# Second attention: score pairs in groups of three, products in groups of up to two, and three GpSimd operations on VectorE

### What does this kernel compute?

```python
b, n, e = x.shape                       # 4, 4096, 128
qkv = (x @ W_qkv + b_qkv).reshape(b, n, H, D, 3)
qkv = jnp.transpose(qkv, (4, 0, 2, 1, 3))
q, k, v = (qkv[0], qkv[1], qkv[2])
scores = jnp.einsum('bhnd,bhmd->bhnm', q, k) * scale
att = jax.nn.softmax(scores, axis=-1)
out = jnp.einsum('bhnm,bhmd->bhnd', att, v)
out = jnp.transpose(out, (0, 2, 1, 3)).reshape(b, n, e)
return out @ W_proj + b_proj
...
t = t + attention(layernorm(t))
t = t + top2_of_8_experts(layernorm(t))
```

### What was edited?

TensorE's order in a chunk is counted in places: 64 score pairs and the extra place of projection and queries. After every three places come at most two products, and where fewer than two products are ready, group sums may take the room. A product follows its scores by at least a group. The division, the low part of the queries and the addition of the projection go from GpSimd to VectorE, after its additions of key tiles 9 and 15.

```diff
-INVERT_AT, EXTRA_AT, STATS_AT = [3, 4, 5, 6], 13, 22
+INVERT_AT, DIVIDE_AT, EXTRA_AT, STATS_AT = [3, 4, 5, 6], 9, 13, 22
-SUM_LAG = 2
 SLOTS = 3
 PAIRS1 = 2 * T
+PLACES1 = PAIRS1 + 1
...
-                for c in range(J):
-                    if c != FIRST:
-                        pool.wait_ge(s_acc1, b * J + c)
-                        pool.wait_ge(s_dc, (b * J + c) * 4)
-                        pool.tensor_tensor(work[:, 1, :], work[:, 2, :], work[:, 0, :], ALU.mult).then_inc(s_o1, 1)
-                    pool.wait_ge(s_xe, b * J + c + 1)
-                    pool.sem_inc(s_none, 1)
-                    if c != LAST:
-                        pool.tensor_tensor(lo[:, :], work[:, 2, :], hi[:, :].bitcast(F32), ALU.subtract).then_inc(s_qlo, 1)
-                    if c != FIRST:
-                        t = xt[:, CT * (c - 1):CT * c, :]
-                        pool.tensor_tensor(t, t, work[:, 3, :].rearrange("p (t c) -> p t c", c=P),
-                                           ALU.add).then_inc(s_t1, 1)
...
+                def divide1(c):
+
+                    dve.wait_ge(s_acc1, b * J + c + 1)
+                    dve.wait_ge(s_dc, (b * J + c) * 4 + 4)
+                    dve.tensor_tensor(work[:, 1, :], work[:, 2, :], work[:, 0, :], ALU.mult).then_inc(s_o1, 1)
+
+                def use_extra(c):
+
+                    dve.wait_ge(s_xe, b * J + c + 1)
+                    dve.sem_inc(s_none, 1)
+                    if c != LAST:
+                        dve.tensor_tensor(lo[:, :], work[:, 2, :], hi[:, :].bitcast(F32), ALU.subtract).then_inc(s_qlo, 1)
+                    if c != FIRST:
+                        t = xt[:, CT * (c - 1):CT * c, :]
+                        dve.tensor_tensor(t, t, work[:, 3, :].rearrange("p (t c) -> p t c", c=P),
+                                          ALU.add).then_inc(s_t1, 1)
...
                             if kt in INVERT_AT:
                                 invert1(c - 1, INVERT_AT.index(kt))
+                            elif kt == DIVIDE_AT:
+                                divide1(c - 1)
                             elif kt == STATS_AT:
                                 stats1(c - 1)
+                        if kt == EXTRA_AT + 2:
+                            use_extra(c)
...
-                    for kt in range(T):
-                        if c == FIRST and kt in (0, T // 2):
-                            pe.wait_ge(s_kst[2 * kt // T], b * 384 + 384)
-                        scores1(c, kt, 0)
-                        scores1(c, kt, 1)
-                        if kt == EXTRA_AT:
+                    used, summed, done = 0, 0, 0
+                    for place in range(PLACES1):
+                        if place == 2 * EXTRA_AT + 2:
                             slot_free(extra_slot(c))
                             if c != FIRST:
                                 project1(c - 1, bank_of(extra_slot(c)))
                             if c != LAST:
                                 mm(ps[:, bank_of(extra_slot(c)) + 1, :], ws(0), xhT[:, CH * (c + 1):CH * (c + 2)],
                                    start=True, stop=True).then_inc(s_qp, 1)
-                        if kt < 2 and c != FIRST:
-                            values1(c - 1, T + kt - 2)
-                        elif kt == SUM_LAG and c != FIRST:
+                        else:
+                            pair = place - (place > 2 * EXTRA_AT + 2)
+                            if c == FIRST and pair in (0, PAIRS1 // 2):
+                                pe.wait_ge(s_kst[2 * pair // PAIRS1], b * 384 + 384)
+                            scores1(c, pair // 2, pair % 2)
+                        if place % SLOTS != SLOTS - 1 and place != PLACES1 - 1:
+                            continue
+                        if place == SLOTS - 1 and c != FIRST:
+                            values1(c - 1, T - 2)
+                            values1(c - 1, T - 1)
+                        if place == 2 * SLOTS - 1 and c != FIRST:
                             sums1(c - 1, GROUPS1 - 1)
-                        elif kt == 3:
-                            values1(c, 0)
-                            values1(c, 1)
-                        elif kt > 3:
-                            values1(c, kt - 2)
-                        if kt - SUM_LAG in GROUP_AT[1:]:
-                            sums1(c, GROUP_AT.index(kt - SUM_LAG) - 1)
+                        if place < 3 * SLOTS - 1:
+                            continue
+                        ready = min(place - SLOTS - (place - SLOTS > 2 * EXTRA_AT + 2) + 1, PAIRS1 - 4) // 2
+                        room = 2 if place < PLACES1 - 1 else T
+                        while room and used < ready:
+                            values1(c, used)
+                            used += 1
+                            room -= 1
+                            if used - 2 in GROUP_AT[1:]:
+                                summed += 1
+                        if room and summed > done:
+                            sums1(c, done)
+                            done += 1
```

More of the change, by code:

```diff
@@ L992, in _ @@
                     invert1(LAST, k)
-                dve.wait_ge(s_acc1, b * J + J)
-                dve.wait_ge(s_dc, (b * J + LAST) * 4 + 4)
-                dve.tensor_tensor(work[:, 1, :], work[:, 2, :], work[:, 0, :], ALU.mult).then_inc(s_o1, 1)
+                divide1(LAST)
                 dve.wait_ge(s_pr, b * J + J)
```

### What did one profiled run look like?

The page is one execution under the profiler, slowest core; times in us unless marked ns, Lnnn a source line. Parts: engine busy times, 40 slices in busy tenths (PEclk is TensorE's granted clock), DMA queues, the critical chain, the costliest instruction groups (busy, mean ns, idle before and its releaser), DMA issues.

```text
span 4774.8 us, 64582 instructions
## 1 busy us (share of the span) xinstructions
PE 4322.5 (91%) x20768; PEld 1922.2 (40%) x20768; DVE 3291.2 (69%) x3874; ACT 2701.1 (57%) x3296; POOL 599.0 (13%) x367
## 2 busy tenths in 40 slices
PE   6997999997899799999789979999978997999997
PEld 3443433334344333333434433333343443333334
DVE  1355889996236589999613658999861465899986
ACT  1124788883113488888311338888831134888873
POOL 1002011012100200100310020011030002001103
PEclk9999999997999999999799999999979998999997
DMA  1002000001000200000100020000010002000000
GB/s 48 0 1 45 22 14 14 8 8 44 7 1 1 57 16 9 14 8 8 46 5 1 1 60 14 8 14 8 7 49 3 1 1 60 14 8 14 13 3 18
DMA packets 75799, 80.60 MB, mean 17 GB/s; under 512 B 12688, under 2 KB 56880, under 8 KB 75440
## 3 DMA queue, kind: packets, MB, share of 16 engines
q1 hardware_dynamic: 75440, 76.07, 6.7%
HBM read 17.30 MB, written 8.39 MB: 5 GB/s over the span
## 4 chain that ended last, share of the span: by engine, by line
PE 85%; DVE 7%; issue 3%; SPq 3%; ACT 1%; POOL 0%; DMA 0%; DVEq 0%; ACTq 0%; POOLq 0%
PE ps L1352 24%; PE ps L1362 21%; PE ps L1158 11%; PE ps L1126 6%; PE ps L1484 5%; PE ps L1372 3%; PE ps L1219 3%; PE ps L1184 3%; PE ps L1206 2%; SPq L440 2%; DVE mx L792 1%; DVE work L871 1%; PE ps L1461 1%; PE ps L1302 1%; PE ps L1142 1%
## 5 line engine op out<-in xcount | busy, mean ns | idle before, releaser
L680 ACT ACTIVATE prob<-ps 128x1024 f32<-128x1024 f32 x2048 | 1986.1, 1024 | 405.7 <-PE ps L1352 405.7
L982 DVE TENSOR_TENSOR psums<-psums,prob 128x2048 f32<-128x2048 f32 x704 | 1633.0, 2320 | 44.8 <-ACT prob L680 28.0
L1352 PE MATMUL ps<-qst,kst 97*128 97x512 f32 x4096 | 1234.8, 424 | 22.8 <-DMA qst<-hi 22.8
L1362 PE MATMUL ps<-prob,v 128*32 128x512 f32 x8192 | 1086.0, 604 | 11.7 <-issue 7.7
L1352 PEld LDWEIGHTS ps<-qst,kst 97*128 97x128 f32 x4096 | 696.2, 189 | 964.4 <-ACT prob L680 802.7
L618 ACT ACTIVATE prob<-ps 128x1024 f32<-128x1024 f32 x288 | 289.0, 1024 | 506.1 <-PE ps L1206 505.3
L1158 PE MATMUL ps<-c,w 128*128 128x512 f32 x1152 | 560.5, 606 | 5.0 <-DVE k L766 5.0
L978 DVE TENSOR_TENSOR psums<-prob 128x2048 f32<-128x2048 f32 x160 | 404.0, 2525 | 206.0 <-ACT prob L680 206.0
L792 DVE TENSOR_REDUCE mx<-ps 128x1 f32<-128x512 f32 x448 | 302.5, 690 | 164.7 <-PE ps L1184 162.6
L1184 PE MATMUL ps<-k,q 128*128 128x512 f32 (+2 forms) x576 | 344.0, 613 | 31.7 <-DVE mx L792 20.1
L1362 PEld LDWEIGHTS ps<-prob,v 128*32 128x32 f32 x8192 | 165.2, 108 | 409.1 <-issue 370.9
(11 more groups left out here) (154 smaller groups left out, 3260.2 us busy)
## 6 DMA issues: line engine op xcount, KB each, us to landing
kst<-prob SPq DMA_DIRECT2D x192, 128.0 KB, 2.4
qst<-hi SPq DMA_DIRECT2D x256, 64.0 KB, 2.0
prob<-in_x SPq DMA_DIRECT2D x16, 512.0 KB, 6.1
qst<-lo SPq DMA_DIRECT2D x128, 64.0 KB, 2.0
out<-work SPq DMA_DIRECT2D x32, 256.0 KB, 2.3
w<-in_L_conv_W SPq DMA_DIRECT2D x4, 1152.0 KB, 9.1
w<-in_L_conv_W SPq DMA_DIRECT2D x4, 576.0 KB, 7.6
ew<-in_L_ffn_expert_w SPq DMA_DIRECT2D x1, 512.0 KB
```

Of the source, the lines that this page charges most:

```text
L680: act.activation(prob[:, kt % RING, 2 * h2:2 * h2 + 2, :], ps[:, bank:bank + 2, :], ACT.Exp, scale=float(P) ** -0.5).then_inc(s_e1, 1)
L982: dve.tensor_tensor(group, group, prob[:, kt % RING, :, :], ALU.add).then_inc(s_sum, 1)
L1352: last = mm(ps[:, bank + i, :], kst[0:97, h, P * kt:P * kt + P], qst[0:97, c % 2, h, :], start=True, stop=True)
L1362: last = mm(ps[D * h:D * h + D, 6, :], v1[:, kt, D * h:D * h + D], prob[:, kt % RING, h, :], start=(kt == 0), stop=(kt == T - 1))
```

### How fast was the old version?

| | before |
|---|---|
| time, median of 3 runs | 4768.68 us (4767.32 to 4778.63) |
| profiled execution: its time, its span | 4776.55 us, 4774.8 us |
| TensorE matmul (PE), busy | 4322.5 us, 91% |
| TensorE weight loads (PEld, beside PE) | 1922.2 us, 40% |
| VectorE (DVE) | 3291.2 us, 69% |
| ScalarE (ACT) | 2701.1 us, 57% |
| GpSimd (POOL) | 599.0 us, 13% |
| mean granted TensorE clock | 0.952 |

### What was predicted before the run?

TensorE was taken to bound the second attention: at most 106 us saved by fewer rounds, 35 to 40 us returned in waits for exponentials, VectorE's extra work off the path. Forecast 4695 us, range 4650 to 4755.

### What happened to the run time?

Faster: a run takes 1.4% less time than it did.

| | before | after |
|---|---|---|
| time, median of 3 runs | 4768.68 us | 4706.62 us (4704.44 to 4707.16) |
| profiled execution: its time, its span | 4776.55 us, 4774.8 us | 4707.16 us, 4705.4 us |
| TensorE matmul, busy | 4322.5 us | 4252.1 us, 90% |
| VectorE, busy | 3291.2 us | 3271.1 us, 70% |
| ScalarE, busy | 2701.1 us | 2658.3 us, 56% |

The ratio is 0.9861, with a 95% interval of 0.9841 to 0.9880: faster by 62 us.

What follows compares the result with a forecast made beforehand.

Steps and rivals of the forecast that it cites:

- 0.33 us and 106 us: TensorE, second attention: each round costs 0.20 us returning to scores plus 0.13 us to products; ten fewer save at most 106 us.
- What came back: PSUM slots, second attention: third pairs wait perhaps 0.2 us for an exponential in some six groups per chunk, 35 to 40 us.
- 1.7 us more per chunk: VectorE, second attention: three added operations of 512 columns, each a quarter of a 2.33 us addition, not on the path.
- 92%: VectorE's share in the second attention's chunks; the added operations still fit beside it, leaving a margin of some 4%.
- The slower ending: ScalarE and three slots set second attention's pace: 176 us lost against 106 won, about 4840 us; chance of slower 0.10.

### Why was the prediction right, with one term mis-sized?

**Main cause.** The kernel took 62 us less, 4706.62 instead of 4768.68 us. TensorE set the pace of the second attention, without a gap (busy 80.00 of 80 us in the kernel before), and each round, from scores to products and back to scores, costs it a fixed time. The change takes ten of the 32 rounds out of each chunk of 512 queries: about 107 us won, of which 43 us were lost again in waits for ScalarE. With the exponentials cut to three quarters in both kernels, so that ScalarE holds up neither, a chunk takes 74.05 us in the old order and 70.69 us in the new: 3.36 us, 0.336 us per round, 107 us in 32 chunks; the medians are 4772.03 and 4668.21 us. The prediction had read 0.33 us and 106 us from the lengths of matmuls in the chain of waits, and this step held.

**The groups, not what came along with them.** With the three operations moved to VectorE and the old order, the kernel took 4773.1 us beside 4776.67 us for the kernel before, a ratio of 0.9992 whose interval holds 1. With the new order and the operations left on GpSimd it took 4703.0 us, ratio 0.9843. With groups of two places instead of three, and all else of the change, its trace has 32 rounds per chunk again, and it took 4771.72 us, ratio 0.9989.

**What came back.** The prediction put it at 35 to 40 us: six groups of three score pairs per chunk whose third pair waits 0.2 us for the exponential that frees its slot. With the shorter exponentials a chunk of the new order takes 70.69 instead of 72.03 us, so what came back is 1.34 us per chunk, 43 us. The total was nearly right, but by luck, for its parts were not. Four groups wait 0.16 us each, those behind a group with a single product and no sums. The other 0.66 us lies in one place that the prediction did not look at, the third group of a chunk: ScalarE copies the finished accumulator there, 0.6 us, between two exponentials, and the third pair of scores waits for the second of them. With the copy one key tile later this group's scores took 1.76 instead of 2.25 us, the kernel took 4690.63 us, and the second attention of an image 568.5 instead of 572.3 us. So the copy was worth 0.5 us; the rest is the wait behind a short group. That is the step that missed: the sum counted the three exponentials of a group and left out what else ScalarE does between them.

**VectorE.** The prediction charged it with 1.7 us more per chunk. The three operations take 0.683 us each, 2.05 us. But its additions became quicker with GpSimd silent beside them, 2327 to 2278 ns in the mean, and 2586 to 2290 ns for the first ones of a group sum, so that VectorE's busy time per chunk fell from 203.08 / 3 = 67.7 us to 200.89 / 3 = 67.0 us. The prediction called its share 92% before the change; the 72.06 of 80 us that it read are 90%, and after the change it was 74.94 of 80 us, 94%. It stayed off the path either way: with GpSimd's operations left where they were VectorE was busy 76.42 of 80 us in the new order and the kernel took no longer.

**The slower ending,** in which ScalarE's three exponentials stretch every group with one product by 0.5 us, did not come. A group with one product lasts 1.58 + 0.99 = 2.57 us, against 3.1 us for three exponentials, but the group behind it has two products, 1.75 + 1.85 = 3.60 us, or group sums. What is left over is done during that group, and only its last slot is late, by 0.16 us.

**The sum.** Forecast 4695 us, measured 4706.62 us. The forecast stood 3 to 8 us below its own terms: 4768.68 - 106 + 35 to 40 is 4698 to 4703 us. The waits, 43 us instead of 35 to 40, are another 3 to 8 us. With both terms as measured the sum is 4768.68 - 107 + 43 = 4705 us, 2 us short, which is no more than runs of one kernel differ by.

### What carries over to other kernels?

Where TensorE is busy without a gap, compare the first matmul of each kind with those behind it: if it is longer, the number of changes is a cost of its own, and longer runs of one kind are worth the difference times the changes saved. Then follow the buffers. In a run as long as the ring of slots, the last member can have to wait for the last consumer of the run before. Whatever else that consumer does in between, a copy of 0.6 us here, is then on the path. Ask where such a copy stands before asking for more buffers.

### What did the runs show of the hardware?

In this kernel the cost of a change belongs to the shape of the matmuls, not to their tensors. Scores after products or sums, which use 32 columns of the array per matmul, begin with 0.43 us instead of 0.23 us; scores after the queries, which use all 128 columns as scores do, take 0.47 us for two, with no dear first one; group sums after products, 32 columns both, take 0.86 us where products after scores take 0.99 us; and the projection, 128 columns, takes 1.09 us after products and 0.89 us after scores. Nor is it the number format: the queries are in fp32 like the products and the scores in fp32r, yet scores after the queries pay nothing, while products after the queries, in the kernel before, take 1.00 us. The Trainium skill, TensorEngine Tiling (Array Packing), section Key Properties, says that changing the tiling mode, as against the tile, drains TensorE; the trace agrees as far as the pattern goes, at 0.20 us one way and 0.13 us the other.

The trace of the kernel after also shows where that time goes (PE is matmuls, PEld weight loads):

```profile
801.92 1.08 PE L1432 MATMUL ps<-xhT,wqkv 128*128 128x512 f32 x2
802.41 0.19 PEld L1358 LDWEIGHTS ps<-qst,kst 97*128 97x128 f32 x1 [0.18 <-ACT prob L667]
...
803.40 1.07 PE L1368 MATMUL ps<-prob,v 128*32 128x512 f32 x8
...
804.39 1.24 PEld L1358 LDWEIGHTS ps<-qst,kst 97*128 97x128 f32 x6 [0.84 <-issue]
```

Behind the queries, of the same shape, the first weight load of the scores starts 0.59 us before the end of the last matmul, and so runs beside it. Behind the products it starts less than 0.1 us before that end, though it waits for nothing that the profile shows. It is the same at every change between 32 and 128 columns from 590 to 1000 us. The extra time is near the length of one such load: 0.20 us for 0.19 us (scores and projection), 0.13 us for 0.11 us (products). So at a change the load comes only when the last matmul is nearly over, and it stands on the path. That reading rests on modelled matmul ends, and no run took the load away.

GpSimd beside VectorE cost VectorE's additions 2% in the mean and the first ones of a group sum 13% or more (2586 ns in the kernel before, 2757 ns with the new order alone, 2290 ns with GpSimd idle). The loss lies in those that met a GpSimd operation. In the kernel before, between 590 and 1040 us, the first additions that met none took 2293 ns, and the twelve that met one 2582 to 3372 ns. The means therefore depend on which additions meet one: with the exponentials shortened in the kernel before, GpSimd at work, the other additions took 2278 ns and the first ones 2641 ns. The Trainium skill, GPSIMD Engine Reference, section Specifications, says that GpSimd shares its SBUF interfaces with VectorE and contends with instructions that have two SBUF inputs, as these additions have; the trace agrees for the first additions, 2293 against 2582 to 3372 ns.
